# Cross-attention's first Q inside the last self-attention tile, with earlier clips and layer norms, in a decoder layer

**Profiler page.** How to read it: one execution, slowest core, us unless ns; L and a number is a source line. 1 busy time by engine, 2 the same in 40 slices (tenths; PEclk the granted TensorE clock), 3 DMA queues, 4 the chain that set the end, 5 groups by cost and what they waited for, 6 DMA issues and landing times. The chain is left out here.

```text
span 998.1 us, 14438 instructions
## 1 busy us (share of the span) xinstructions
PE 937.4 (94%) x5184; PEld 764.0 (77%) x5184; DVE 540.7 (54%) x917; ACT 430.0 (43%) x788; POOL 361.5 (36%) x343
## 2 busy tenths in 40 slices
PE   6599999867999999999999999999999799999994
PEld 4478888655788888888888888888888668888883
DVE  6888888864444344433434444343444746555546
ACT  5566667552443534533543434345234314334323
POOL 5687777631340243223313402412330402222312
PEclk9799999978999999999999999999999799999998
DMA  9311110201120120111101101201102041111002
GB/s 326 117 33 32 33 33 23 85 22 55 43 64 1 43 64 11 54 40 42 42 21 42 57 6 42 63 0 42 53 0 85 1 171 43 43 42 42 0 0 84
DMA packets 25544, 49.91 MB, mean 50 GB/s; under 512 B 3488, under 2 KB 3488, under 8 KB 25120
## 3 DMA queue, kind: packets, MB, share of 16 engines
q1 hardware_dynamic: 25504, 49.39, 16.1%
HBM read 43.09 MB, written 2.10 MB: 45 GB/s over the span
## 5 line engine op out<-in xcount | busy, mean ns | idle before, releaser
L1308 DVE TENSOR_TENSOR q_lo<-cR,q_hi 128x512 fp32r<-128x512 f32 x64 | 44.3, 692 | 134.0 <-ACT q_hi L1215 134.0
L1432 POOL TENSOR_TENSOR c_probs<-c_probs,c_mx 128x1024 f32<-128x1024 f32 x16 | 30.5, 1903 | 225.9 <-DVE c_mx L1347 225.9
L59 PE MATMUL cR<-wd_hi,c_ot_lo 128*128 128x512 f32 x256 | 102.2, 399 | 0.0
L59 PE MATMUL eF<-big_hi,x_cols_lo 128*128 128x512 f32 x256 | 100.0, 391 | 1.1 <-PEq L963 1.1
L61 PE MATMUL cR<-wd_hi,c_ot_hi 128*128 128x512 f32 x256 | 100.6, 393 | 0.0
L59 PE MATMUL cR<-x_cols_hi,big_lo 128*128 128x512 f32 x256 | 100.2, 391 | 0.0
L60 PE MATMUL cR<-wd_lo,c_ot_hi 128*128 128x512 f32 x256 | 100.1, 391 | 0.0
L61 PE MATMUL cR<-x_cols_hi,big_hi 128*128 128x512 f32 x256 | 100.1, 391 | 0.0
L61 PE MATMUL eF<-big_hi,x_cols_hi 128*128 128x512 f32 x256 | 99.7, 390 | 0.0
L60 PE MATMUL eF<-big_lo,x_cols_hi 128*128 128x512 f32 x256 | 99.7, 390 | 0.0
L60 PE MATMUL cR<-x_cols_lo,big_hi 128*128 128x512 f32 x256 | 99.7, 389 | 0.0
(11 more groups left out here) (238 smaller groups left out, 2312.0 us busy)
## 6 DMA issues: line engine op xcount, KB each, us to landing
raw<-in_w_q SPq DMA_DIRECT2D x32, 256.0 KB, 2.9
raw<-in_w_d SPq DMA_DIRECT2D x32, 256.0 KB, 2.9
raw<-in_w_e SPq DMA_DIRECT2D x8, 1024.0 KB, 5.4
raw<-in_w_kv SPq DMA_DIRECT2D x16, 256.0 KB, 2.8
v_st<-v_st SPq DMA_DIRECT2D x32, 128.0 KB, 2.3
raw<-in_w_qkv SPq DMA_DIRECT2D x12, 256.0 KB, 4.8
x_tok<-in_x_rows SPq DMA_DIRECT2D x1, 2048.0 KB, 11.1
raw<-in_ctx_cols SPq DMA_DIRECT2D x8, 256.0 KB, 4.6
```

The source lines that it names most:

```text
L59: nc.tensor.matmul(out, ll, rh, start=start, stop=False)
L1308: return nc.vector.tensor_tensor(dst, src, hi.bitcast(F32), ALU.subtract).then_inc(done, 1)
L1432: nc.gpsimd.tensor_tensor(v2, v2, mx[:].unsqueeze(2).broadcast_to([P, 4 * TH, S]), ALU.subtract).then_inc(shifted, 1)
```

**Timings so far.**

| | before |
|---|---|
| time, median of 3 runs | 1000.58 us (999.81 to 1002.31) |
| the profiled execution's own time | 1000.31 us |
| its span | 998.1 us |
| TensorE busy | 937.4 us, 94% of the span |
| VectorE busy | 540.7 us, 54% |
| ScalarE busy | 430.0 us, 43% |
| GpSimd busy | 361.5 us, 36% |
| mean granted TensorE clock | 0.971 of full |

**Reference program.**

```python
def self_attn(x):
    q, k, v = split(clip(x @ Wqkv.T, -8, 8))
    q, k = layer_norm(q) * qw + qb, layer_norm(k) * kw + kb
    p = softmax(causal(q @ k.T * 16**-0.5 + alibi))      # 32 heads
    return (p @ v) @ Wout.T
def cross_attn(x, ctx):                                  # 8 groups of 4 query heads
    Q, K, V = x @ Wq.T, ctx @ Wk.T, ctx @ Wv.T
    return softmax(causal(Q @ K.T * 128**-0.5)) @ V @ Wd.T
x = layernorm(x + self_attn(x))
x = layernorm(x + cross_attn(x, ctx))
x = layernorm(x + top2_experts(x))
```

**Patch.**

- The stage now loads cross-attention's operands in the order V weights, first half of the context, K weights, Q weights, second half of the context. Step 6 projects V in place of K and V; the last step projects K and then the four heads of the first Q.
- Layer-norm statistics of a finished tile are taken one tile a step. Those of the first four tiles are finished by GpSimd and ScalarE in step 5, and their transposes come in steps 6 and 7 in place of those of the first six tiles.
- VectorE splits one unit of the context in place of three; GpSimd takes the others.
- In the opening VectorE clips V of tile 0 and splits Q of tile 0 ahead of the layer norm of tile 1, and GpSimd splits two weight units (13, 15) after `split_x(2)`, not before `split_k(0)`.
- Cross-attention begins with its first scores, and projects the next K before its first step; the last four tiles are turned there.

```diff
...
-        BANKS = [R[0], R[1], SC[:, 0, :], SC[:, 1, :], R[0], T[1]]
+        BANKS = [R[1], R[0], SC[:, 0, :], SC[:, 1, :]]
+
+        q0 = [a[:, :, HALF:].rearrange("p t (b h s) -> p t b h s", b=2, h=HG) for a in top["xt"]]
+        wq0 = [a[:, 2 * C:3 * C, :] for a in top["big"]]
+        q_done, q_hi, q_lo = top["q_done"], top["q_hi"], top["q_lo"]
 
...
-        WK, CTX0, WV, CTX1, WQ = range(0, 1), range(1, 5), range(5, 6), range(6, 10), range(10, 14)
-        BY_DVE = CTX0[1:]
-        EARLY = range(NT - 2)
+        WV, CTX0, WK, WQ, CTX1 = range(0, 1), range(1, 5), range(5, 6), range(6, 10), range(10, 14)
+        BY_DVE = CTX0[1:2]
+        EARLY, MIDDLE = range(TH), range(TH, NT - 1)
 
         def later_unit(part, m):
...
                 elif i == NT - 2:
-                    pe.wait_ge(top["k_lo"], 1)
+                    pe.wait_ge(nt.lo, 2)
                 else:
-                    pe.wait_ge(nt.lo, 2)
+                    pe.wait_ge(q_lo, 3)
...
+            def project_q0(h):
+                wait_later(pe, WQ[h])
+                pe.wait_ge(nt.lo, TH)
+                pe.wait_ge(*((top["k_lo"], 1), (y_added, NT - 1), (q_lo, 1), (q_lo, 2))[h])
+                for c in range(C):
+                    last = products(nc, R[1 - h % 2][:, :], [a[:, h, c * DK:(c + 1) * DK] for a in wq0],
+                                    [a[:, c, 0:HALF] for a in top["xt"]], start=(c == 0), stop=(c == C - 1))
+                last.then_inc(q_done, 1)
 
...
                 if two:
                     pe.wait_ge(*((y_added, i) if i else (qk_clipped, 2)))
                     project(i + 2, 1, R[1][:, :])
-                elif one:
-                    pe.wait_ge(y_added, NT - 2)
-                    wait_later(pe, WK[0])
...
-                    project_kv(1, range(0, 2))
                 else:
+                    pe.wait_ge(y_added, NT - 2)
+                    nt.turn(pe, EARLY[0:1], BANKS)
                     pe.wait_ge(top["vt_out"], 1)
-                    pe.wait_ge(y_added, NT - 1)
-                    nt.turn(pe, EARLY[0:2], BANKS)
...
-                elif one:
-                    project_kv(1, range(2, C))
+
+            def last_step(i):
+                scores(i)
+                turn_att(i - 1)
+                pe.wait_ge(nt.lo, 1)
+                project_kv(0)
+                pe.wait_ge(masked, 4 * i + 2)
+                nt.turn(pe, EARLY[2:], BANKS)
+                project_out(i - 1)
+                turn_probs(i, 0, False)
+                turn_probs(i, 1, False)
+                project_q0(0)
+                weigh(i, 0)
+                turn_probs(i, 2, False)
+                weigh(i, 1)
+                turn_probs(i, 3, False)
+                project_q0(1)
+                weigh(i, 2)
+                weigh(i, 3)
+                project_q0(2)
+                turn_att(i)
+                project_q0(3)
+                project_out(i)
 
             pe.wait_ge(ident_in, 1)
...
                 pe.wait_ge(w_lo[m], NU // 2)
-            for i in range(NT):
+            for i in range(NT - 1):
                 step(i)
-            pe.wait_ge(att_out, 2 * NT - 1)
-            pe.wait_ge(pt_lo, 4 * NT)
-            pe.wait_ge(nt.lo, 1)
-            nt.turn(pe, EARLY[2:], BANKS)
-            turn_att(NT - 1)
-            project_out(NT - 1)
+            last_step(NT - 1)
 
...
 
+            def q0_hi(h):
+                act.wait_ge(q_done, h + 1)
+                nc.scalar.activation(q0[0][:, :, :, h, :],
+                                     R[1 - h % 2][:, :].rearrange("p (t b s) -> p t b s", b=2, s=S),
+                                     ACT.Copy).then_inc(q_hi, 1)
...
+                spread_k(i + 1)
+                if not two:
+                    act.wait_ge(top["v_done"], 1)
+                    nc.scalar.activation(top["v_cols"][:], R[0][:, :], ACT.Copy).then_inc(top["vt_out"], 1)
...
+                if i == TH + 1:
+                    act.wait_ge(nt.shifted, 1)
+                    nt.norm_act(EARLY, nt.normed)
                 if two:
                     norm(i + 2)
-                elif one:
-                    act.wait_ge(top["k_done"], 1)
-                    act.wait_ge(kblk_hi, NT)
-                    act.wait_ge(kblk_lo, NT)
-                    nc.scalar.activation(top["k"][0][:], R[1][:, :], ACT.Copy).then_inc(top["k_hi"], 1)
-                    later(CTX1[0:3])
                 else:
                     nt.split_hi(act, EARLY[0:2], BANKS)
-                    nt.norm_act(EARLY[2:], nt.normed)
-                    later(CTX1[3:])
+                    later(WK)
                     later(WQ)
                 if i + 3 < NT:
                     split_x(i + 3)
                 elif two:
-                    later(WK)
+                    later(WV)
                     later(CTX0)
+
+            def last_step(i):
+                split_v(i)
+                att_hi(i - 1)
+                exps(i, 0)
+                act.wait_ge(top["k_done"], 1)
+                act.wait_ge(kblk_hi, NT)
+                act.wait_ge(kblk_lo, NT)
+                nc.scalar.activation(top["k"][0][:], R[1][:, :], ACT.Copy).then_inc(top["k_hi"], 1)
+                nt.split_hi(act, EARLY[2:], BANKS)
+                exps(i, 1)
+                probs_hi(i, 0)
+                probs_hi(i, 1)
+                later(CTX1[0:2])
+                act.wait_ge(scores_done, 2 * NT)
+                q0_hi(0)
+                probs_hi(i, 2)
+                probs_hi(i, 3)
+                later(CTX1[2:])
+                q0_hi(1)
+                q0_hi(2)
+                att_hi(i)
+                q0_hi(3)
+                act.wait_ge(nt.shifted, 2)
+                nt.norm_act(MIDDLE, nt.normed)
...
+                chain.link(last)
+
+            def q0_lo(h):
+                dve.wait_ge(q_hi, h + 1)
+                nc.vector.tensor_tensor(q0[1][:, :, :, h, :],
+                                        R[1 - h % 2][:, :].rearrange("p (t b s) -> p t b s", b=2, s=S),
+                                        q0[0][:, :, :, h, :].bitcast(F32), ALU.subtract).then_inc(q_lo, 1)
 
             def later(ms):
...
@@ -679,17 +735,16 @@
                 if two:
                     clip_qk(i + 2, 0)
                     stats(i + 2, 0)
-                elif one:
+                    sums(i, 0)
+                else:
                     later(BY_DVE)
                     clip_v(NT - 1)
-                else:
-                    nt.invert(dve, EARLY)
-                    nt.shift(EARLY)
-                sums(i, 0)
                 if i > 0:
                     add_out(i - 1)
                 probs_lo(i, 0)
                 probs_lo(i, 1)
+                if not two:
+                    sums(i, 0)
                 sums(i, 1)
                 invert(i)
                 if two:
@@ -697,21 +752,53 @@
                     chain = Chain(dve, step_n, STEPS_N * i)
                     aggregate(i + 2, chain)
                     rsqrt_start(nc, chain, mv[:, :, 1], rstd[:]).then_inc(guessed, 1)
-                elif one:
-                    dve.wait_ge(y_added, NT - 2)
-                    nt.stats(dve, EARLY)
+                if i > 0:
+                    x_stat(i - 1)
                 probs_lo(i, 2)
                 probs_lo(i, 3)
                 gather(i, 0)
                 gather(i, 1)
                 if two:
                     clip_v(i + 1)
-                elif one:
-                    dve.wait_ge(top["k_hi"], 1)
-                    nc.vector.tensor_tensor(top["k"][1][:], R[1][:, :], top["k"][0][:].bitcast(F32),
-                                            ALU.subtract).then_inc(top["k_lo"], 1)
                 else:
                     nt.split_lo(dve, EARLY[0:2], BANKS)
+                if i == TH:
+                    chain = Chain(dve, x_step, 0)
+                    x_aggregate(EARLY, chain)
+                    rsqrt_start(nc, chain, nt.mv[:, 0:TH, 1], nt.rstd[:, 0:TH]).then_inc(x_guessed, 1)
+
+            def last_step(i):
+                mask(i, 0)
+                row_max_of(i, 0)
+                att_lo(i - 1)
+                mask(i, 1)
+                row_max_of(i, 1)
+                dve.wait_ge(top["k_hi"], 1)
+                nc.vector.tensor_tensor(top["k"][1][:], R[1][:, :], top["k"][0][:].bitcast(F32),
+                                        ALU.subtract).then_inc(top["k_lo"], 1)
+                nt.split_lo(dve, EARLY[2:], BANKS)
+                sums(i, 0)
+                add_out(i - 1)
+                probs_lo(i, 0)
+                probs_lo(i, 1)
+                sums(i, 1)
+                invert(i)
+                q0_lo(0)
+                x_stat(i - 1)
+                probs_lo(i, 2)
+                probs_lo(i, 3)
+                gather(i, 0)
+                q0_lo(1)
+                gather(i, 1)
+                chain = Chain(dve, x_step, 2)
+                x_aggregate(MIDDLE, chain)
+                cols = slice(MIDDLE[0], MIDDLE[-1] + 1)
```

(181 more changed lines are left out.)

74 lines of the change are left out of this document (27 added, 47 removed).

**Forecast.** The prediction took TensorE to bound the kernel, through idle waits and low clock. From 1000.6 us it took 14 us around the last tile and 1 us in the opening, giving 985.6 us; it predicted 985.5 us, between 978 and 994.

**Outcome.** The kernel now needs 2.3% less time.

The changed kernel takes 978.13 us (median of 4 runs, 977.36 to 980.25), against 1001.32 us (median of 4, 999.81 to 1002.31) for the kernel before on the same chip, in which a fourth run is counted beside the three of the table above. The ratio is 0.9773, with a 95% interval of 0.9752 to 0.9794: it is 2.3% faster, 23.2 us by the medians. The profiled execution has a span of 975.6 us (998.1 before) and a mean granted TensorE clock of 0.983 (0.971 before).

What follows compares the result with a forecast made beforehand.

Steps and rivals of the forecast that it cites:

- What bounds the stretch: Last self-attention tiles to first cross-attention step: TensorE's waits and low clock leave 24.1 us in reach.
- the step that failed: Around the last tile: 14 us of 24.1 us taken, as its layer norm and step 6's wait for GpSimd's splits remain.
- The clock as a part of the sum: From 204 to 239 us: TensorE busy 21.80 us at clock 0.66, 14.4 us at full clock; expected to stay up mostly.
- The lighter list of VectorE: Around the last tiles: two context splits and most layer-norm work leave VectorE's list; no size of its own.
- The opening: Before the first scores: 1.82 us wait goes, Q's split costs some, the early clip brings only itself; 1 us gained.
- The way to the other side: Seven steps: longer GpSimd and VectorE work delays each over 2 us, eating 15 us, giving 1001 us; chance of slower 0.04.

**Why the prediction held in its direction and fell short in its size.**

The main cause of the 23.2 us is that the four products of cross-attention's first Q now run inside the last self-attention tile, where TensorE used to wait for the vector engines and fell to its lower clock. With these products alone put back behind that tile, the kernel took 993.08 us in place of 978.13 us. The two were timed at different times, each beside the kernel before, with ratios to it of 0.9931 and 0.9773: the difference is 1.58%, 15.8 us (10.8 to 20.8 us at the widest), or about two thirds of the gain. Below, residual i is VectorE's addition of tile i's output projection, and step i is self-attention's step for tile i.

- **What bounds the stretch.** The prediction said that TensorE's waits and its clock around the last tile are all that is in reach, 24.1 us. That held nearly. Left out were a second wait of 1.5 us at 200 us, a clock of 0.79 from 182 to 190 us (1.4 us) and three short waits behind 239 us, some 4 us together. From residual 4 to the second step of cross-attention the changed kernel gained 23.3 us (+0.52 to -22.78 us against the kernel before), and outside of it hardly anything.
- **How much of it is taken: the step that failed.** The prediction took 14 us of the 24.1 us, since the last tile's layer norm would have less work to cover it and step 6 would wait for GpSimd's splits. It was 23.3 us, some 9 us more. TensorE waits 0.3 us for GpSimd's splits in step 6; at the head of cross-attention it waits 1.1 us as the stage begins, which it did before too, and 1.5 us for the split of K. The last tile's normalisation ends 5.7 us after residual 7 starts (226.62 + 0.55 - 221.52), and TensorE meanwhile runs V's transposes, the first scores and the transposes of tiles 4 and 5; those of tiles 6 and 7 and the next K follow without a wait. From the last residual to the first row maximum it is now 12.9 us, where it was 19.9 us with the Q in it. No row stood for the size of the discount. All waits from 175 to 262 us now make 3.8 us together, 19.4 us before.
- **The clock as a part of the sum.** The prediction took 7.4 us for it from the busy time and the granted clock. Idle matmuls in the waits of the kernel before brought its clock from 0.66 to 1.00 in that stretch, and from 0.79 to 1.00 in step 6, and its time down by 0.69%, 6.9 us. So the clock did cost time on the critical path, though less than the 8.8 us that the same reckoning gives for the two stretches. With the first Q put back, idle matmuls returned 0.53%, some 5.3 us of the 15.8 us, where the reckoning gives 7.7 us.
- **The lighter list of VectorE.** The prediction counted it among the means and gave it no size of its own. With two context splits put back to VectorE the span grew by 2.7 us and residual 5 came 4.3 us later. All parts of the change besides the first Q's place make 6.9 us together. What the other 4 us come from, K's projection in the last step and the earlier layer norms among them, no run took apart.
- **The opening.** The prediction gave 1 us, by the wait of 1.82 us for tile 0's normalised Q going away and Q's split costing some of it, and said that clipping V sooner brings only itself. The first scores came 0.84 us sooner. The wait went: beside GpSimd's weight split the small steps of tile 0's layer norm had taken 1.23 us and 1.22 us, and they now take 0.17 us and 0.16 us. The first transposes came 2.50 us sooner (19.66 us, 22.16 us before), so that 1.66 us of it was given back: the wait ahead of the first scores grew from 10.67 us to 12.41 us. Q's split on VectorE ran in that stretch beside GpSimd's spreading of K and took 3.52 us for two instructions. That it is what was given back is read from the trace; no run took it away. With only the clip moved in the kernel before, the first scores came 0.10 us sooner after the transposes ahead of them, and the time of one run was 1000.30 us.
- **The way to the other side.** The prediction named over 2 us of delay in each step by the longer lists of GpSimd and VectorE. It came in one step only: residual 4 came 22.84 us after residual 3, where it was 21.89 us.

The rows of GpSimd and ScalarE that carry this last point, from the timelines of the changed kernel in step 5:

```profile
153.16 0.20 POOL L890 TENSOR_TENSOR ln_tmp<-ln_tmp,ln_rstd 128x4 f32<-128x4 f32 x1
153.31 1.91 POOL L905 TENSOR_TENSOR probs<-probs,mx 128x1024 f32<-128x1024 f32 x1
```

```profile
155.25 1.06 ACT L511 ACTIVATE probs<-probs 128x1024 f32<-128x1024 f32 x1 [2.40 <-POOL probs L905]
```

and the same shift of the probabilities in the kernel before:

```profile
151.31 1.91 POOL L804 TENSOR_TENSOR probs<-probs,mx 128x1024 f32<-128x1024 f32 x1 [1.65 <-DVE mx L624]
```

GpSimd's inverse roots for the first four tiles run from 149.36 us to 153.3 us, just ahead of the shift of the scores, so that the shift starts 2.0 us later and TensorE waits 0.8 us at 157.84 us for what follows. That this is what the 0.95 us of step 5 consists of is read from the trace; no run took it away.

**What to carry to other kernels.**

Where a pipeline of tiles drains, look for products of the next stage whose operands are ready, and set them into the waits of the last tile: they fill the waits and also hold TensorE's clock, and both count. As a first figure for the gain, take the waits plus the busy time that the clock cost, and give a discount only for a wait that a named row shows to stay. Idle matmuls returned only 6.9 of 8.8 us and 5.3 of 7.7 us of the clock's part, so count that part as an upper bound. A wait that names the last item of an engine's list need not be a wait for that item alone: moving the item alone ahead changed the name of a 10.7 us wait and not its length.

**What the runs showed of the hardware.**

- Time lost to the granted clock can be had back in part by matmuls that compute nothing: 64 of 128x512 in six waits gave 6.9 us of the 8.8 us that busy time and clock gave.
- The length of a wait alone did not tell whether the clock fell. With the first Q put back and idle matmuls added, one wait of 1.1 us was followed by a fall to 0.54 and 0.50 in the two windows from 209 to 219 us, in which TensorE was busy throughout; so the fall came after the wait, in work that had no gap of its own. The changed kernel kept 1.00 through waits of 1.1 and 1.5 us, and the kernel before with idle matmuls kept it through this one of 2.29 us:

```profile
224.21 0.66 PE L327 MATMUL aT<-ident,att 128*128 128x128 f32 x4 [2.29 <-POOL att L825]
```

- VectorE's small instructions become long beside GpSimd. A `tensor_tensor` on 128x2 took 0.16 us alone, and 1.22 us beside GpSimd's weight split and 1.73 us beside its spreading of K in the kernel before. A `tensor_scalar` on 128x2, which has one SBUF input, grew as well, to 1.23 us beside the weight split where it took 0.17 us alone. The two instructions in the kernel before, beside the split, and in the changed kernel, alone:

```profile
17.02 1.23 DVE L67 TENSOR_SCALAR rstd<-mv 128x2 int32<-128x2 int32 x1
18.28 1.22 DVE L74 TENSOR_TENSOR tmp<-rstd 128x2 f32<-128x2 f32 x1
```

```profile
16.52 0.17 DVE L67 TENSOR_SCALAR rstd<-mv 128x2 int32<-128x2 int32 x1
16.72 0.16 DVE L74 TENSOR_TENSOR tmp<-rstd 128x2 f32<-128x2 f32 x1
```

VectorE's timeline of the changed kernel in the opening, with Q's split beside GpSimd's spreading of K, and the same step of the layer norm beside GpSimd and alone:

```profile
24.74 3.52 DVE L814 TENSOR_TENSOR qz_lo<-qk_col,qz_hi 128x256 fp32r<-128x256 f32 x2 [0.56 <-ACT qz_hi L483]
...
30.66 1.18 DVE L74 TENSOR_TENSOR tmp<-rstd 128x2 f32<-128x2 f32 x1
...
32.27 0.16 DVE L74 TENSOR_TENSOR tmp<-rstd 128x2 f32<-128x2 f32 x1
```

The page "SBUF — State Buffer" of the Trainium skill, under "Who interferes with whom", says that a VectorE instruction with two SBUF inputs contends with a GpSimd instruction that reads SBUF; the rows of `tensor_tensor` agree (1.22 and 0.16 us). The same split of Q took GpSimd 1.40 us in the kernel before, so moving it to VectorE made it longer there.
